# A step recurrence on TensorE: output products of two steps side by side in 64x32 tiles, taken per half of the channels

**Profile.** The page is one execution under the profiler, slowest core; times in us unless marked ns, Lnnn a source line. Parts: engine busy times, 40 slices in busy tenths (PEclk is TensorE's granted clock), DMA queues, the critical chain, the costliest instruction groups (busy, mean ns, idle before and its releaser), DMA issues. The chain is left out here.

```text
span 2188.4 us, 69676 instructions
## 1 busy us (share of the span) xinstructions
PE 1356.3 (62%) x24537; PEld 985.2 (45%) x24538; DVE 1269.5 (58%) x2588; ACT 776.2 (35%) x1140; POOL 974.2 (45%) x1226
## 2 busy tenths in 40 slices
PE   4500015799999999999524344059999986774000
PEld 2200014577777777777423232025555546664000
DVE  5585535466666666666498588866666641221333
ACT  3553412344444444444311212015555552332000
POOL 4367843455545445555124122024444433443776
PEclk9755558899999999999855576559999997997555
DMA  2054446435445334444343152222222215996222
GB/s 57 21 179 126 114 124 194 92 92 103 94 98 101 92 99 100 95 102 95 97 143 96 32 173 92 82 68 81 79 79 79 78 42 166 287 307 206 61 66 61
DMA packets 247007, 238.13 MB, mean 109 GB/s; under 512 B 31727, under 2 KB 218541, under 8 KB 246953
## 3 DMA queue, kind: packets, MB, share of 16 engines
q1 hardware_dynamic: 211321, 171.40, 28.3%
q0 software_dynamic: 21808, 53.48, 10.0%
q10 hardware_dynamic: 13824, 12.59, 1.8%
HBM read 140.48 MB, written 99.91 MB: 110 GB/s over the span
## 5 line engine op out<-in xcount | busy, mean ns | idle before, releaser
L839 DVE TENSOR_TENSOR c_aq<-c_q,c_a 128x256 f32<-128x256 f32 x1024 | 434.2, 424 | 254.5 <-PE c_q L774 225.4
L774 PE MATMUL c_q<-c_aq,c_rot 64*64 64x128 f32 x8176 | 426.8, 271 | 3.1 <-issue 3.1
L853 ACT ACTIVATE c_a<-c_args,c_half_ln 128x1024 f32<-128x1024 f32 x256 | 285.1, 1114 | 356.0 <-PE c_args L726 356.0
L787 PE MATMUL c_ys<-c_aq,c_cy 64*64 64x256 f32 x4096 | 321.2, 378 | 1.4 <-issue 1.1
L1704 DVE TENSOR_REDUCE a_top<-a_psA 128x1 f32<-128x512 f32 (+3 forms) x352 | 216.7, 639 | 108.4 <-PE a_psA L1611 103.6
L1760 ACT ACTIVATE a_pt<-a_psB 128x512 f32<-128x512 f32 (+1 forms) x352 | 188.9, 562 | 232.2 <-PE a_psB L1625 231.6
L762 PE MATMUL c_q<-s_mv,s_st 64*64 64x128 bf16 x4096 | 256.9, 221 | 10.4 <-DMA s_mv<-hdp 2.8
L774 PEld LDWEIGHTS c_q<-c_aq,c_rot 64*64 64x64 f32 x8176 | 229.3, 134 | 42.4 <-issue 5.7
L719 PE MATMUL c_args<-s_alog,c_sel 64*64 64x512 bf16 x1024 | 208.5, 384 | 11.5 <-DMA s_marg<-lnp 5.8
L726 PE MATMUL c_args<-s_marg,c_sel 56*64 56x256 bf16 x2048 | 205.1, 277 | 0.0
L885 POOL TENSOR_TENSOR c_rot<-c_eye_j,s_cos_c 128x512 f32<-128x512 f32 x64 | 66.9, 1045 | 261.6 <-PE c_ys L787 259.9
(11 more groups left out here) (307 smaller groups left out, 2843.8 us busy)
## 6 DMA issues: line engine op xcount, KB each, us to landing
qk<-q_parts SPq DMA_DIRECT2D x48, 384.0 KB, 4.0
hdp<-t_hparts SPq DMA_DIRECT2D x48, 256.0 KB
s_st<-st SPq DMA_DIRECT2D x128, 96.0 KB
s_mv<-hdp SPq DMA_DIRECT2D x256, 48.0 KB
s_mv<-hdp SPq DMA_DIRECT2D x512, 24.0 KB
rows<-s_zeros SPq DMA_DIRECT2D x32, 384.0 KB, 2.4
x_x<-rows POOLq DMA_DIRECT2D x48, 256.0 KB, 5.9
x_w<-keys_values ACTq DMA_DIRECT2D x96, 128.0 KB, 3.8
```

The source lines that it names most:

```text
L774: ins = nc.tensor.matmul(q[64 * y:64 * y + 64, half, x, 0:P], rot[64 * x:64 * x + 64, slot, v, :], aq[64 * x:64 * x + 64, j % 4, y, cols], ...
L787: ins = nc.tensor.matmul(ys[64 * y:64 * y + 64, x, 0:DI], cy[64 * x:64 * x + 64, slot, y, 64 * v:64 * v + 64], aq[64 * x:64 * x + 64, j % ...
L839: nc.vector.tensor_tensor(aq[:, j % 4, :, cols], q[:, half, :, 0:P], a[:, j % RING_A, :, cols], ALU.mult).then_inc(aq_ready, 1)
L853: ins = nc.scalar.activation(a[:, at:at + 2, :, :].rearrange("p u y e -> p u (y e)"), args[:, :, :], ACT.Tanh, bias=half_ln2[:, 0:1], scal ...
```

**Starting point.**

| what | before |
|---|---|
| time, median of 3 runs | 2183.24 us |
| the profiled execution's own time | 2190.02 us |
| its span, first to last instruction | 2188.4 us |
| TensorE matmuls (PE), weight loads (PEld), busy in the span | 1356.3 us, 985.2 us |
| VectorE, ScalarE, GpSimd busy in the span | 1269.5 us, 776.2 us, 974.2 us |
| the recurrence, first to last rotation (L774) | 398.0 to 1075.8 us |
| output matmuls (L787): records, median duration | 4096, 376 ns |
| mean granted TensorE clock, whole span | 0.816 |

**Computes.**

```python
dt = softplus(x @ W_dt.T + b_dt + dt_bias);  dtA = dt[..., None] * A
denom = 1.0 - dtA / 2.0
A_bar = (1.0 + dtA / 2.0) / denom            # (8, 512, 256, 32)
B_bar = dt[..., None] / denom
def step(state, inp):
    A_t, Bb_t, B_t, x_t, C_t, c_t, s_t = inp
    state = A_t * state + Bb_t * B_t[:, None, :] * x_t[:, :, None]
    real, imag = state[..., :half], state[..., half:]
    state = jnp.concatenate([real * c_t - imag * s_t, real * s_t + imag * c_t], axis=-1)
    y_t = jnp.einsum('bds,bs->bd', state, C_t)
    return (state, y_t)
```

**Change tried.** The output products of steps j-1 and j are now issued together in each half of an odd step, for 128 channels at a time. Each product has a stationary block of 32 columns in place of 64, so that two row groups, two values of y and two steps take eight 64x32 tiles. The y rows of even and odd steps land 32 partitions apart and are stored by four transfers in place of two. The last of the 32 passes of 16 steps is no longer written out behind the loop; the loop runs 32 times and its last pass also does the inputs and arguments of steps that do not exist. `hdp` is stored with the batches of odd steps in another order, so that a chunk of `mv` is loaded with 6 transfers in place of 12 (the state matrices' 2 come on top in both).

```diff
                     for c in range(3):
                         sp.dma_start(d["lnp"][c, bass.ds(h * 4 + f, 1)].rearrange("a (q p) e -> p (a q) e", p=P),
                                      lparts[:, r, c, :].rearrange("p (q e) -> p q e", e=DI)).then_inc(stored, 16)
-                    for c, part in enumerate((0, 1, 2, 0, 1, 0)):
-                        sp.dma_start(d["hdp"][1:, f % 2, c, bass.ds(h * 2 + f // 2, 1), :].rearrange("(q p) a e -> p (q a) e", p=P),
-                                     hparts[:, r, part, :].rearrange("p (q e) -> p q e", e=DI)).then_inc(stored, 16)
-
-                    sp.wait_ge(stored, (h * 4 + f) * 144 + 160)
+                    for odd in range(2):
+                        place = h * 2 + f // 2 if odd else h + f // 2 * 2
+                        for c, part in enumerate((0, 1, 2, 0, 1, 0)):
+                            rows_out = d["hdp"][1:, f % 2, c, bass.ds(place, 1), :].rearrange("(q p o) a e -> o p (q a) e", p=P // 2, o=2)
+                            sp.dma_start(rows_out[odd], hparts[odd::2, r, part, :].rearrange("p (q e) -> p q e", e=DI)).then_inc(stored, 16)
+
+                    sp.wait_ge(stored, (h * 4 + f) * 240 + 256)
                     sp.sem_inc(slot_free, 1)
-            sp.wait_ge(stored, 16 * (1 + 9 * B))
+            sp.wait_ge(stored, 16 * (1 + 15 * B))
             sp.wait_ge(kept, 16 * (1 + B))
 
         @block.vector
@@ -644,7 +646,7 @@
         mv, st, zeros = s.mv, s.st, s.zeros
         rot = k.sb("rot", [P, 2, 8, 64])
         tmp = k.sb("tmp", [P, 8, 64])
 ...
-        cy = k.sb("cy", [P, 2, 2, 8 * 66])
+        cy = k.sb("cy", [P, 2, 2, 4 * 66])
         a = k.sb("a", [P, RING_A, 2, DI])
         aq = k.sb("aq", [P, 4, 2, DI])
         yb = k.sb("yb", [P, 2, DI])
@@ -658,7 +660,7 @@
 
         arg_loaded, mv_loaded = (arg_loaded0, arg_loaded1), (mv_loaded0, mv_loaded1)
         block = ctx.enter_context(nc.Block())
 ...
-        n_arg, n_mv = 1, 14
+        n_arg, n_mv = 1, 8
 
         @block.sync
         def _(sp):
@@ -674,22 +676,22 @@
                 for x in range(2):
                     sp.dma_start(st[64 * x:64 * x + 24, slot, :, :, :].rearrange("r u s n -> r u (s n)"),
                                  d["st"][bass.ds(u0, CH)].rearrange("u r s n -> r u (s n)")).then_inc(mv_loaded[slot], 16)
-                    for term in range(2):
-                        lo = 64 * x + 12 * term
-                        steps = d["hdp"][bass.ds(u0 + term, CH)]
-                        sp.dma_start(mv[lo:lo + 12, slot, 0::2, :, :].rearrange("r u o e -> r u (o e)"),
-                                     steps[0::2, :, :, 2 * x:2 * x + 2, :].rearrange("u k c o e -> (k c) u (o e)")).then_inc(mv_loaded[slot], 16)
-                        for o in range(2):
-                            sp.dma_start(mv[lo:lo + 12, slot, 1::2, o, :],
-                                         steps[1::2, :, :, 2 * o + x, :].rearrange("u k c e -> (k c) u e")).then_inc(mv_loaded[slot], 16)
+                    lo = 64 * x
+                    sp.dma_start(mv[lo:lo + 12, slot, :, :, :].rearrange("r u o e -> r u (o e)"),
+                                 d["hdp"][bass.ds(u0, CH), :, :, 2 * x:2 * x + 2, :].rearrange("u k c o e -> (k c) u (o e)")).then_inc(mv_loaded[slot], 16)
+                    for o in range(2):
+                        sp.dma_start(mv[lo + 12:lo + 24, slot, :, o, :],
+                                     d["hdp"][bass.ds(u0 + 1, CH), :, :, 2 * o + x, :].rearrange("u k c e -> (k c) u e")).then_inc(mv_loaded[slot], 16)
 
             def store(g):
 
                 sp.wait_ge(y_banks, g + 2)
                 sp.sem_inc(sp_passed, 1)
                 for y in range(2):
-                    sp.dma_start(d["y"][bass.ds(g * BODY, BODY), :, y, :, :].rearrange("v k x e -> (v k) (x e)"),
-                                 yb[64 * y:64 * y + 2 * BODY, :, :].rearrange("r x e -> r (x e)")).then_inc(y_stored, 16)
+                    for odd in range(2):
+                        lo = 64 * y + 32 * odd
+                        steps = d["y"][bass.ds(g * BODY, BODY), :, y, :, :].rearrange("(v o) k x e -> o v k (x e)", o=2)
+                        sp.dma_start(steps[odd], yb[lo:lo + BODY, :, :].rearrange("r x e -> r (x e)")).then_inc(y_stored, 16)
 
             for slot in range(2):
                 load(slot, slot)
@@ -705,8 +707,10 @@
                     sp.wait_ge(mv_used, c + 1)
                     load(c + 2, slot)
                 store(i)
+            sp.sem_inc(arg_loaded[0], 16 * n_arg)
+            sp.sem_inc(mv_loaded[0], 16 * n_mv)
             store(NB - 1)
-            sp.wait_ge(y_stored, (NB + 1) * 32)
+            sp.wait_ge(y_stored, (NB + 1) * 64)
             sp.wait_ge(filled, NB * 16)
 
         @block.tensor
@@ -775,25 +779,27 @@
                                                aq[64 * x:64 * x + 64, j % 4, y, cols], start=False, stop=True)
                 ins.then_inc(q_ready, 1)
 
-            def output(i, j):
-
-                slot, v = j // 8 % 2, j % 8
-                if j == 0:
+            def outputs(i, j, half):
+
+                slot, w = j // 8 % 2, j % 8 // 2
+                if j == 0 and half == 0:
 
                     pe.wait_ge(y_banks, i + 1)
                     pe.sem_inc(pe_passed, 1)
-                for y in range(2):
-                    for x in range(2):
-                        ins = nc.tensor.matmul(ys[64 * y:64 * y + 64, x, 0:DI], cy[64 * x:64 * x + 64, slot, y, 64 * v:64 * v + 64],
-                                               aq[64 * x:64 * x + 64, j % 4, y, :], start=j == 0, stop=j == BODY - 1)
-                if v == 7:
+                cols = slice(half * P, (half + 1) * P)
+                for odd in range(2):
+                    for y in range(2):
+                        for x in range(2):
+                            lo, window = 64 * y + 32 * odd, 32 * (2 * w + odd)
+                            ins = nc.tensor.matmul(ys[lo:lo + 32, x, cols], cy[64 * x:64 * x + 64, slot, y, window:window + 32],
+                                                   aq[64 * x:64 * x + 64, (j + odd) % 4, y, cols], start=j == 0 and half == 0, stop=j == BODY - 2,
+                                                   skip_group_check=True)
+                if w == 3 and half == 1:
                     ins.then_inc(rot_used, 1)
 
-            def body(i, last):
+            def body(i):
                 for m in range(BODY // 2):
-                    more = not (last and m >= BODY // 2 - 2)
                     for j in (2 * m, 2 * m + 1):
-                        end = last and j == BODY - 1
                         if j % 8 == 0:
 
                             pe.wait_ge(rot_ready, i * (BODY // 8) + j // 8 + 1)
@@ -802,14 +808,12 @@
 
                             pe.wait_ge(aq_ready, i * (2 * BODY) + 2 * j + half + 1)
                             pe.sem_inc(pe_passed, 1)
-                            if not end:
-                                inputs(i, j + 1, half)
-                                rotate(i, j, half)
+                            inputs(i, j + 1, half)
+                            rotate(i, j, half)
                             if j % 2 == 0:
-                                if more:
-                                    arguments(i, m + 2, half)
+                                arguments(i, m + 2, half)
                             else:
-                                output(i, j - 1 + half)
+                                outputs(i, j - 1, half)
 
             for n in range(2):
                 for part in range(2):
@@ -817,9 +821,8 @@
 
             for half in range(2):
                 inputs(0, 0, half, only=True).then_inc(q_ready, 1)
-            with pe.Fori(0, NB - 1) as i:
-                body(i, False)
-            body(NB - 1, True)
+            with pe.Fori(0, NB) as i:
+                body(i)
 
         @block.vector
         def _(dve):
@@ -843,7 +846,7 @@
         def _(act):
 
             act.sem_inc(y_banks, 1)
-            act.sem_inc(y_stored, 32)
+            act.sem_inc(y_stored, 64)
             act.wait_ge(picked, 1)
 
             def decay(i, m):
@@ -855,21 +858,16 @@
                 ins.then_inc(decay_ready, 1)
 
             def copy_out(i):
-                act.wait_ge(y_stored, (i + 1) * 32)
+                act.wait_ge(y_stored, (i + 1) * 64)
                 act.wait_ge(rot_used, (i + 1) * (BODY // 8))
                 nc.scalar.activation(yb[:, :, :], ys[:, :, 0:DI], ACT.Copy).then_inc(y_banks, 1)
 
-            def body(i, last):
-                for m in range(BODY // 2):
-                    if not (last and m >= BODY // 2 - 2):
-                        decay(i, m + 2)
-                copy_out(i)
-
             decay(0, 0)
             decay(0, 1)
-            with act.Fori(0, NB - 1) as i:
-                body(i, False)
-            body(NB - 1, True)
+            with act.Fori(0, NB) as i:
+                for m in range(BODY // 2):
+                    decay(i, m + 2)
```

(9 more changed lines are left out.)

**Forecast.** TensorE's order of work was taken as the bound: odd halves falling from 0.71 to 0.60 us, changes of tile shape included, save 2 x 0.11 us in 256 pairs, 56 us, giving 2125 us, range 2080 to 2195.

**Outcome.** The kernel now needs 2.7% more time.

The kernel became slower: 2239.03 us (median of 4 runs, 2232.45 to 2247.29) against 2179.99 us (4 runs) for the kernel before on the same chip, a ratio of 1.027 (95% interval 1.023 to 1.031).

A forecast was written before the change was run, and what follows sets the result against it.

The forecast's parts named there:

- TensorE's order of work bounds the loop, so a cheaper output product helps: Recurrence: TensorE, busy 99%, sets the pace, not VectorE's product between rotations; the change acts on the outputs' 0.43 us.
- Eight tiles stream together, 0.21 to 0.23 us for 16 records: Output products of an odd half: eight tiles at once over 128 columns take as long as a rotation; issue no worse.
- 0.05 us for each change of tile shape: Switches between 64x64 and 64x32 tiles, four a pair: estimated at 0.05 us each, bringing the odd half to 0.60 us.
- its way to a slower kernel: Tile changes: array runs empty, about 0.15 us each; odd half 0.8 us, kernel 2229 us; chance of slower 0.19.
- Only the halves count: Whole recurrence: the gain was summed from odd halves alone, 2 x 0.11 us in each of 256 pairs, 56 us.
- The tanh bounds a pair at 2.27 us: Pair of steps: first arguments to end of tanh take 2.22 us and the next arguments wait, so about 2.27 at least.
- The transfers and the loop save little: Around the recurrence: fewer transfers save little; extra stores, small GpSimd operations and invalid last inputs cost a microsecond or two.

**Why the prediction was wrong.**

**The main cause.** The output products are issued in the odd halves: the two halves of an odd step, 128 channels each, with inputs, rotation and output products in this order. All matmuls but the new output products work in tiles of 64 columns. Each change between 64x64 and 64x32 tiles stops TensorE for 0.11 to 0.17 us, and the new order makes two of them in each of the 512 odd halves. In a half the way in costs 0.11 us (from the rotation to the output products 0.34 in place of 0.23), and the way back 0.16 to 0.17 (16 records take 0.38, of which 0.21 to 0.22 is streaming). So 0.27 to 0.28 us are lost where 0.21 are saved, and an odd half takes 0.78 us in place of 0.71. That is about 34 us of the 52 by which the recurrence grew (679 to 731 us); 15 us more come from a gap at the turn of the loop, told below.

Three experiments show that it is the shape. With the eight products of a half in 64x64 tiles, same number and order, an odd half took 0.72 us. With both halves' products in one block, which halves the number of changes, the kernel took 2198.96 us in place of 2239.03. With one extra matmul of 16 columns behind each product of the old kernel, a 64x32 tile gave 2319.0 us and a 64x64 tile 2227.71 (one run each). That the array runs empty at a change fits the timelines: at a change the weight loads start only with their own first matmul, after 0.17 to 0.20 us idle, where otherwise they start up to 0.22 us ahead of it. This is a reading of the timelines and was not measured apart.

The Trainium skill, "TensorEngine Tiling (Array Packing)", section Tiling Modes, says that changing the tiling mode drains TensorE. The traces agree: about 0.1 us on the way in and 0.16 on the way out, for which the page has no figure.

**TensorE's order of work bounds the loop, so a cheaper output product helps.** Right in the first part: TensorE was busy for 99% of a stretch of 100 us before the change, and each lengthening of its list lengthened the loop. It is not one to one when the list gets shorter: with the products in one block 0.28 us of changes fell away per pair of steps and the time fell by only 0.16, because TensorE then waited for VectorE.

**Eight tiles stream together, 0.21 to 0.23 us for 16 records.** Right. A second set of 16 records behind the first added 0.22 us, and issuing them cost nothing beyond.

**0.05 us for each change of tile shape.** This is the step that failed. The prediction saw the changes but priced them by an estimate without a row, and that decided the sign: two changes per half were put at 0.10 us and measured 0.27 to 0.28. The mechanism was named: its way to a slower kernel took 0.15 us for each change, 0.80 us a half and 2229 us. The price was nearly right (0.27 to 0.28 for two, 0.78 us a half), and that the time came so close to 2239 is partly luck: the half was put 0.02 us too high, about 10 us in all, and the turn of the loop was left out. The price of 0.15 was the part of a record that isn't streaming, and it could be read before: an output record had a median of 376 ns, and by two records per tile in 0.43 us about 215 of them are streaming. That this part and the cost of a change are one thing isn't shown.

**Only the halves count.** The sum had its whole gain and loss within the odd halves. That missed a part. At each turn of the loop TensorE now stops for 0.47 us beyond its usual pace, 32 times, 15 us in all, and 0.09 us once more per pass. With the new loop and new transfers but the old products there was no such gap, and the kernel took 2181.74 us; with the new products in the old loop the gap was there (0.85 us from the products to the next inputs). So it belongs to the new products. It isn't the changes of shape alone: with the eight products in 64x64 tiles 0.30 us of the gap stayed, and the old products with a small 64x32 matmul behind each, two changes per half, had none. What is left is the number or the order of the products. That it is the number is only argued: the list of a half grew from 20 to 28 matmul records, and TensorE's sequencer may no longer be far enough ahead to hide the turn.

**The tanh bounds a pair at 2.27 us,** from its first arguments to its end, so that nothing is gained beyond. This never came to bear: a pair of steps in mid-pass takes 2.7 us in the kernel after, and 2.6 us with the two halves' products in one block.

**The transfers and the loop save little.** Right: the new loop and the new transfers with the old output products gave 2181.74 us, a ratio of 0.998 (0.996 to 1.000).

**What to carry to other kernels.**

Count the changes of tile shape in a loop before splitting a matmul into smaller tiles. Here one excursion from 64x64 to 64x32 tiles and back cost 0.27 to 0.28 us, more than the 0.21 us that eight tiles side by side saved over four, so a block in the other shape must save more than that, or all of the loop must use one shape. Putting two blocks together gave 40 of the 59 us back. In a trace the cost shows as idle time of the weight loads with the reason "issue", ahead of the first load of the other shape: 0.17 to 0.18 us each time here.

Look at the turn of a loop apart from its body. Here a turn that cost nothing before took 0.47 us once the products behind it had changed, over a quarter of the loss.

**What the runs showed of the hardware.**

- In this loop a change of tile shape on TensorE costs 0.10 to 0.12 us from 64x64 to 64x32 and about 0.16 us back, at the granted clock of 1.00. With a single small matmul between the two changes it is the same in sum (0.26), and 0.18 of it is left against a small matmul in a 64x64 tile.
- Eight 64x32 tiles do stream side by side: 16 further float32 records of 128 columns took 0.22 us.
- A loop can begin to be fetched again without growing in instructions: with the same number of TensorE instructions as the kernel after, and only 64-column in place of 32-column stationary blocks and a larger buffer, the instruction queue moved 149 packets in place of 23, eight or nine in about every second pass. Passes with them took 37 to 40 us, most of the others 21 to 22, and the kernel took 2464.28 us in place of 2239.03. What decides it isn't shown. The packets of the instruction queue are worth a look whenever an experiment moves the time by more than its edit can explain.
- A 16-column float32 matmul in the same tile shape behind four larger products cost 0.09 us (45 us in 512 halves, one run), where at most 0.03 was expected.
